# Attention denominators of a graph transformer layer: one row per head, inverted on 16 rows and spread to the channels by TensorE

### Which function is being tuned?

```python
xn = layernorm(x)                                   # x: 1250 x 512
h = layernorm(xn) * gamma + beta
mean = segment_sum(h[src], dst) / max(degree, 1)    # 21250 edges
gnn = relu(mean @ W_l.T + b_l + h @ W_r.T) + xn
q, k, v = relu(xn @ Wq.T), relu(xn @ Wk.T), xn @ Wv.T        # 16 heads of 32 channels
vk = einsum('nhc,nhd->hcd', [v, 1], k)              # the appended 1 gives the denominators
a = einsum('nhd,hcd->nhc', q, vk)
mix = (a[..., :-1] / (a[..., -1:] + 1e-15)) @ W_proj.T + b_proj
x1 = x + gnn + mix
y = layernorm(x1)
# product-key experts: 8 heads of 256 channels, 2 x 256 keys, 16 best of each half,
# 16 best of their sums; down- and up-rows by the sum of the two indices
s0, s1 = l2norm(layernorm_affine(y @ Wq_ffn.T + bq)) halves @ l2norm(keys).T
fs, fi = top16(top16(s0) + top16(s1))
out = x1 + sum over (h, k) of gelu(y . down[fi]) * softmax(fs) * up[fi]
```

### What was edited?

The denominators are now made with one row per head: the key sums stand in `Kc`, with 16 columns for each of four channel groups, so four accumulating products give 16x125 numbers. ScalarE copies 16x125, VectorE inverts them in place in a step of its own (`invert`), which in an iteration stands right behind the norms and ahead of the one-hots. TensorE spreads the inverses to the 128 channels of each group with a constant matrix `Eh` (`spread`), behind the queries of tile i + 2 in an iteration and at three places of the prologue. VectorE's multiplication reads the spread inverses from PSUM. GpSimd makes the constants for `Kc` and `Eh` at the start. (The declaration of the semaphores `inverted` and `den_spread` is left out below.)

```diff
--- before.py
+++ after.py
@@ -89,7 +89,7 @@
         dp = arena[:, 20584:21096]
-        den, projS = dp[:, 0:4 * T].rearrange("p (g t) -> p g t", g=4), dp[0:T, :]
+        den, projS = dp[0:16, 0:T], dp[0:T, :]
         fs = arena[0:T, 21096:21224].rearrange("p (h r) -> p h r", h=H)
@@ -97,7 +97,8 @@
         icol = arena[:, 27496:27496 + NC + GROUPS_MAX * GC].bitcast(U32)
-        Kb = arena[:, 27832:28344].rearrange("p (g c) -> p g c", g=4)
+        Eh = arena[0:16, 27832:28344].rearrange("p (g c) -> p g c", g=4)
+        Kc = arena[:, 18336:18400].rearrange("p (g h) -> p g h", g=4)
         bq3 = arena[0:65, 28344:29368].bitcast(BF16)
@@ -336,6 +337,11 @@
                 step(nc.gpsimd.memset(bmask[32 * b:32 * b + 32, 32 * b:32 * b + 32], 1.0))
+            step(nc.gpsimd.memset(Kc[:, :, :], 0.0))
+            for b in range(4):
+                step(nc.gpsimd.memset(Kc[32 * b:32 * b + 32, :, :].rearrange("p g h -> p (g h)")[:, b::20], 1.0))
+            step(nc.gpsimd.tensor_copy(Eh.rearrange("p g (b c) -> p (g b) c", b=4),
+                                       ident[0:16, 0:16].unsqueeze(2).to_broadcast([16, 16, 32])))
             for ap, value in ((ones[:, :], 1.0), (minus_half[:, :], -0.5), (zero16[:, :], 0.0), (onesb[:, :], 1.0)):
@@ -553,7 +559,7 @@
                 act.wait_ge(x1_ready, m + 1)
-                nc.scalar.activation(den, ps[:, bank, 0:4 * T].rearrange("p (g t) -> p g t", g=4), ACT.Copy,
+                nc.scalar.activation(den, ps[0:16, bank, 0:T], ACT.Copy,
                                      bias=EPS_DEN).then_inc(den_out, 1)
@@ -854,12 +860,15 @@
 
-            def attend(m, need, done):
+            def invert(m):
                 dve.wait_ge(den_out, m + 1)
+                nc.vector.reciprocal(den, den).then_inc(inverted, 1)
+
+            def attend(m, bank=7):
+                dve.wait_ge(den_spread, m + 1)
                 dve.wait_ge(q_loaded, m * 16 + 16)
-                k = done(nc.vector.reciprocal(den, den))
-                need(k)
-                nc.vector.tensor_tensor(pin, qm, den, ALU.mult).then_inc(pin_ready, 1)
+                nc.vector.tensor_tensor(pin, qm, ps[:, bank, 0:4 * T].rearrange("p (g t) -> p g t", g=4), ALU.mult)\
+                    .then_inc(pin_ready, 1)
 
@@ -986,7 +995,8 @@
                     norms_out(n)
-
+                if ahead is not None:
+                    invert(ahead)
                 dve.wait_ge(wh_ready, i + 1)
@@ -1013,7 +1023,7 @@
                     add_neighbours(ahead, need, done)
-                    attend(ahead, need, done)
+                    attend(ahead)
 
@@ -1082,20 +1092,23 @@
                 dve.wait_ge(attn_ready, 1)
-                nc.vector.tensor_tensor(Kb[:, :, :], ksum[:, :].unsqueeze(2).to_broadcast([128, 4, 128]),
-                                        bmask[:, :].unsqueeze(1).to_broadcast([128, 4, 128]), ALU.mult)\
+                nc.vector.tensor_tensor(Kc[:, :, :], Kc[:, :, :], ksum[:, :].unsqueeze(2).to_broadcast([128, 4, 16]),
+                                        ALU.mult)\
                     .then_inc(attn_ready, 1)
                 nc.vector.tensor_tensor(Mb[:, :, :], ps[:, 5, :].rearrange("p (g c) -> p g c", g=4),
                                         bmask[:, :].unsqueeze(1).to_broadcast([128, 4, 128]), ALU.mult)\
                     .then_inc(attn_ready, 1)
                 add_neighbours(2, need, done, x1[:, 2, :])
-                attend(0, need, done)
+                invert(0)
+                attend(0, 6)
                 sum_up(0, need, done)
                 norm_x1(0, True)
+                invert(1)
                 center_weights(3, need, done)
-                attend(1, need, done)
+                attend(1, 5)
                 sum_up(1, need, done)
-                attend(2, need, done)
+                invert(2)
+                attend(2, 5)
                 sort_scores(0, 0)
@@ -1272,8 +1285,14 @@
                 for g in range(4):
-                    last = nc.tensor.matmul(ps[:, bank, T * g:T * g + T], Kb[:, g, :], qm[:, g, :], start=True, stop=True)
+                    last = nc.tensor.matmul(ps[0:16, bank, 0:T], Kc[:, g, :], qm[:, g, :], start=(g == 0), stop=(g == 3))
                 last.then_inc(den_ps, 1)
+
+            def spread(m, bank=7):
+                pe.wait_ge(inverted, m + 1)
+                for g in range(4):
+                    last = nc.tensor.matmul(ps[:, bank, T * g:T * g + T], Eh[:, g, :], den, start=True, stop=True)
+                last.then_inc(den_spread, 1)
 
@@ -1335,7 +1354,7 @@
                 else:
-                    pe.wait_ge(den_out, 3)
+                    pe.wait_ge(pin_ready, 4)
                 for b in range(4):
@@ -1345,6 +1364,8 @@
                 queries(n, 2)
+                if cur is None:
+                    spread(2, 5)
                 if p is not None:
@@ -1402,6 +1423,7 @@
                 last.then_inc(mixed_ps, 1)
+                spread(0, 6)
                 pe.wait_ge(mixed_ready, 1)
@@ -1410,7 +1432,10 @@
                 transpose_y(0)
-                head(0)
+                pe.wait_ge(yT_ready, 1)
+                queries(0, 0)
+                spread(1, 5)
+                queries(0, 1)
                 project(1)
@@ -1440,6 +1465,8 @@
                     head(n2)
+                if m is not None:
+                    spread(m)
 
```

More of the change, by code:

```diff
@@ L199, in build @@
         q_spilled = [sem(f"q_spilled{u}") for u in range(2)]
-        attn_ready = sem("attn_ready")
+        attn_ready, inverted, den_spread = map(sem, "attn_ready inverted den_spread".split())
         p_high, p_middle, p_low, index_step = map(sem, "p_high p_middle p_low index_step".split())
```

### What does the profiler show before the change?

How to read it: one execution, slowest core, us unless ns; L and a number is a source line. 1 busy time by engine, 2 the same in 40 slices (tenths; PEclk the granted TensorE clock), 3 DMA queues, 4 the chain that set the end, 5 groups by cost and what they waited for, 6 DMA issues and landing times.

```text
span 1049.5 us, 14295 instructions
## 1 busy us (share of the span) xinstructions
PE 866.0 (83%) x4095; PEld 529.2 (50%) x4095; DVE 803.6 (77%) x2686; ACT 318.6 (30%) x643; POOL 400.5 (38%) x481
## 2 busy tenths in 40 slices
PE   2999999999698989978889889789789798692404
PEld 1444656566346455545545555555556465461303
DVE  5785281010379378998998999999989999999993
ACT  1223101011134542252442423522513525334020
POOL 3453253423041645454554554553453522221000
PEclk9999999999999998988988889889889788796656
DMA  9633755645430224324324324333243200000000
GB/s 212 248 129 113 244 159 168 206 131 193 169 110 1 91 91 120 101 91 120 114 91 136 131 85 133 125 96 125 91 119 102 91 1 11 1 11 1 11 0 10
DMA packets 30017, 109.67 MB, mean 104 GB/s; under 512 B 4056, under 2 KB 7500, under 8 KB 28532
## 3 DMA queue, kind: packets, MB, share of 16 engines
q0 software_dynamic: 14400, 70.79, 21.6%
q1 hardware_dynamic: 14494, 37.09, 10.8%
q10 hardware_dynamic: 1046, 0.87, 0.4%
HBM read 94.65 MB, written 14.08 MB: 104 GB/s over the span
## 4 chain that ended last, share of the span: by engine, by line
DVE 40%; PE 35%; issue 14%; DMA 4%; POOL 3%; DVEq 2%; POOLq 1%; ACT 1%; ACTq 0%
PE ps L1156 12%; PE ps L1284 6%; DVE arena L912 5%; DVE side L911 5%; DVE side L907 4%; PE ps L1383 4%; DVE side L916 4%; DVE side L919 4%; PE ps L1187 3%; PE ps L1231 3%; DVE GT L1025 3%; DVE arena L972 2%; DVE arena L967 2%; DMA arena<-planes,islot 2%; POOL arena L388 2%
## 5 line engine op out<-in xcount | busy, mean ns | idle before, releaser
L388 POOL DMA_INDIRECT arena<-planes,islot x180 | 200.4, 1113 | 119.9 <-PE ps L1187 59.2
L1284 PE MATMUL ps<-wbig,yT 128*125 128x512 f32 x320 | 151.6, 619 | 2.6 <-ACT yT L566 2.6
L1187 PE MATMUL ps<-arena 128*128 128x512 bf16 x540 | 132.9, 387 | 0.0
L1156 PE MATMUL ps<-wbig,arena 128*125 128x512 f32 x240 | 111.4, 615 | 3.8 <-issue 2.2
L1319 PE MATMUL ps<-knT,side 128*125 128x256 f32 x320 | 90.4, 432 | 16.5 <-ACT side L587 16.5
L1284 PEld LDWEIGHTS ps<-wbig,yT 128*125 128x125 f32 x320 | 61.2, 197 | 73.1 <-issue 69.7
L1383 PE MATMUL ps<-arena 128*128 128x32 f16 x630 | 61.8, 287 | 37.9 <-issue 30.1
L838 DVE TENSOR_TENSOR arena<-iotaN,ecol 128x768 f16 x30 | 30.6, 1067 | 74.5 <-PE ps L1187 57.0
L1319 PEld LDWEIGHTS ps<-knT,side 128*125 128x125 f32 x320 | 66.9, 215 | 36.1 <-ACT side L587 19.6
L1383 PEld LDWEIGHTS ps<-arena 128*128 128x128 f16 x630 | 61.0, 235 | 43.5 <-issue 35.3
L597 ACT ACTIVATE arena<-ps 125x512 f32<-125x512 f32 x80 | 46.8, 595 | 97.0 <-PE ps L1319 88.7
(11 more groups left out here) (218 smaller groups left out, 1591.2 us busy)
## 6 DMA issues: line engine op xcount, KB each, us to landing
wbig<-in_w_ffn SPq DMA_DIRECT2D x5, 1024.0 KB, 13.7
wbig<-in_w_first SPq DMA_DIRECT2D x4, 1024.0 KB, 18.7
planes<-arena SPq DMA_DIRECT2D x10, 375.0 KB
arena<-planes,islot POOLq DMA_INDIRECT x180, 5.1
x_kept<-arena SPq DMA_DIRECT2D x10, 250.0 KB
arena<-R_kept SPq DMA_DIRECT2D x10, 250.0 KB
arena<-x_kept SPq DMA_DIRECT2D x10, 250.0 KB
arena<-q_kept SPq DMA_DIRECT2D x10, 250.0 KB, 10.0
```

The source lines that it names most:

```text
L388: nc.gpsimd.indirect_dma_start(rows[:, u, :], None, planes[:, :], bass.IndirectOffsetOnAxis(ap=islot[:, s, u:u + 1], axis=0)).then_inc(row ...
L1156: last = nc.tensor.matmul(ps[0:T, bank, :], lhs[:, k, :], w[:, k, :], start=(k == 0), stop=(k == KC - 1))
L1187: last = nc.tensor.matmul(ps[:, 7, :], d_ap, rows[:, u, D * j:D * j + D], start=False, stop=False, skip_group_check=True)
L1284: nc.tensor.matmul(ps[0:T, j % 2, :], yT[:, k, :], WqT[:, j, k, :], start=(k == 0), stop=False)
```

### How long did it take before?

| | before |
| --- | --- |
| median of 3 runs, us | 1051.24 |
| lowest and highest, us | 1045.63, 1054.22 |
| profiled execution: its time, its span, us | 1051.3, 1049.5 |
| mean granted TensorE clock | 0.887 |
| TensorE matmul busy, us | 866.0 |
| VectorE busy, us | 803.6 |
| ScalarE busy, us | 318.6 |
| GpSimd busy, us | 400.5 |
| chain that ended last, share by engine | DVE 40%, PE 35%, issue 14% |

### Faster or slower?

Change in run time: +0.6%.

| | before | after |
| --- | --- | --- |
| median, us (20 runs each) | 1049.13 | 1055.68 |
| lowest and highest, us | 1045.63, 1054.22 | 1052.50, 1061.29 |
| ratio to before, 95% interval | | 1.006, 1.0047 to 1.0072 |
| profiled execution: its time, its span, us | 1051.3, 1049.5 | 1052.5, 1050.7 |
| TensorE matmul busy, us | 866.0 | 874.8 |

A ratio is estimated from all executions of both kernels, so it can differ a little from the quotient of the two medians. The changed kernel is 6.5 us slower, although VectorE works 27 us less. Tiles are counted here by iteration: tile 4 is the stretch of iteration 4, which the earlier trace rows show, and the first tile is that of iteration 0.

A forecast was written before the change was run, and what follows sets the result against it. It took a serial chain as the bound: VectorE from sort to one-hots, then expert-weight matmuls, then VectorE's reduction into GT. Terms: +5.6 - 2.3 + 2.2 = +5.5 us, to 1056.7 us, expected between 1050.5 and 1062.

The forecast's parts named there:

- The removed reciprocal: Loop, VectorE: the old 3.27 us reciprocal runs inside the expert-weight matmul window; taking it away only lengthens VectorE's wait.
- The seventh tile: Loop's last tile: VectorE goes straight on to a sort, so 3.27 - 0.93 = 2.3 us are won.
- The price of the new inversion: VectorE ahead of the one-hots: 16x125 reciprocal, about 0.93 us by a line through 8 and 500 columns.
- A term that was sized a little high: Six loop tiles followed by the wait: the new inversion lies on the chain, 6 x 0.93 = +5.6 us.
- the spread is free: TensorE in the loop: the spread, 1.13 us, falls into 3.46 us of idle time and costs nothing.
- The forecast's rival: Loop, lower clock: late queries' products, spread no longer fits; seven tiles 1.13 us each, 1065 us; over 1% slower: chance 0.09.
- The prologue: Spreads of tiles 1 and 2 in TensorE's queue delay first scores and first sort: two times 1.13, +2.2 us.
- What was counted as nothing: More constants at the start and the smaller key matrix: counted as no cost.

### Why was the prediction right?

**The main cause.** The changed kernel takes 1055.68 us against 1049.13 us, 6.5 us or 0.6% more (ratio 1.0047 to 1.0072). The change took a 3.27 us reciprocal on VectorE out of a stretch in which VectorE would otherwise wait, and put a 0.92 us one into the stretch on which everything waits, ahead of the one-hots that release the expert-weight matmuls. With this inversion cut to one column in the seven tiles of the loop, and all else as changed, the ratio to the kernel before fell to 1.0011 (0.9993 to 1.0029), and the stretch from the norms to the reduction of the expert weights from 14.55 us to 13.79 us (13.81 us before the change). Where a tile's time is given below, it is this stretch.

**The removed reciprocal was worth nothing in six tiles of seven.** The prediction said that it ran while TensorE worked on the expert weights (6.23 us), after which VectorE waited another 0.65 us. This is shown: VectorE's wait there grew to 3.96 us. With the inversion of 128x500 put back behind the spread it took 3.27 us again, the wait was 0.66 us, and the stretch was as long as with a one-column inversion, 13.79 us. That kernel took 1054.8 us (ratio 1.0042, 1.0022 to 1.0062), which by time alone is not told apart from the changed kernel; what it shows, its trace shows. The seventh tile, where a sort follows directly, was forecast to win 2.3 us and won 2.51 us.

**The price of the new inversion.** A straight line between two durations of the same instruction (0.20 us for 8 columns, 3.27 us for 500) gave 0.93 us for 125; it took 0.92 us. The fewer rows bought nothing by themselves, the fewer columns did: on 16 rows one column took 0.14 us and 125 took 0.92 us, 6.3 ns a column; on 125 to 128 rows 8 columns took 0.20 us and 500 took 3.27 us, 6.2 ns a column. The Trainium skill, on the page "VectorE: DVE Perf Modes" under "Why `tensor_reduce` can't reduce along partition axis", calls each of the 128 partition lanes an independent pipeline that streams along the free dimension; the traces agree, with these two prices.

**A term that was sized a little high.** The forecast counted the inversion's whole duration in each of six tiles, +5.6 us. On the chain it cost 0.74 to 0.82 us in four of them, because the next instruction began before it ended (at 0.84 us after its start). In the first tile, which lost 0.54 us, it cost nothing of its own: with one column in place of 125 that tile took 14.82 us, as with the whole inversion (14.81 us). The trace's total for the six, 5.8 us, is so near to the forecast only because one tile lost 2.13 us, which the sum had not counted. That part of the agreement is luck.

**A step that held in four tiles of six: the spread is free.** The prediction read 3.46 us of idle time on TensorE ahead of the expert weights in one tile and took it for all. In four of the six tiles the spread did fall into such a gap: in one of them the stretch took 14.52 us with the spread cut to one column and 14.55 us with the whole one. In the first tile the gap had been only 0.56 us at a granted clock of 1.00, the expert weights began 0.34 us after the last one-hot, and the spread's 1.08 us is what delayed them: with it cut to one column the tile took 14.48 us instead of 14.81 us. By time alone the cut of the loop's spreads is not told apart from the changed kernel (ratio 1.0055, 1.0031 to 1.0079).

**The forecast's rival, seen in single tiles.** The rival was that at a lower granted clock the queries' products last until the one-hots are ready, so that the spread no longer fits into TensorE's idle time. In the tile of iteration 2 the clock was granted at 0.50 and 0.52 (the 1.2 GHz level) between 535 and 545 us, and the expert weights began 1.49 us after the last one-hot; 1.08 us of that was the spread, the rest the late queries. The traces of the runs show such tiles too: with the inversion moved behind the spread the expert weights of two tiles were 2.91 us and 0.86 us late (granted clock 0.50 and 0.58 in the first of them, 0.50 in the 5 us ahead of the second), and with the loop's spreads cut those of one tile were 0.97 us late (0.50 and 0.53). The other five traces show no such tile. The rival priced this at seven tiles and 8 us; it does not set the result. The Trainium skill, on "TensorE: Matmul & The Clock Gate" under "What's actually happening", describes a gate between these two levels, with half rate as the resting state and the full one released by activity. Here the levels agree; between 530 and 535 us, right before the half-rate stretch, TensorE had been busy for 2.90 us, against 3.63 us in the trace of the kernel before, where the clock stayed at 1.00.

**The prologue.** Two spreads of 1.13 us each in TensorE's queue ahead of the first scores were to cost 2.2 us. The first sort came 2.20 us later, counted from the end of the first part of the queries. With both cut to one column it came 1.55 us earlier than in the changed kernel, and the ratio was 1.004 (1.0025 to 1.0056), which overlaps with that of the changed kernel; with both tripled 4.14 us later, and the ratio rose to 1.0118 (1.0095 to 1.014).

**What was counted as nothing.** The constants delay TensorE's first transposes from 6.11 us to 7.63 us, but GpSimd's step of the first norm waits for a DMA until 15.13 us before the change and 15.66 us after it, so that most of that delay has room to vanish. With the loop's inversion and the prologue's spreads both cut to one column, the ratio was 0.9994 (0.9976 to 1.0012): no third cost shows, though one of up to about 2 us is not excluded.

**What stays open.** With 0.78 us for the slow tile, as in its neighbours, the terms give 4.4 - 2.5 + 2.2 = 4.1 us (an estimate from the two traces); as traced they give 5.5 us; the medians differ by 6.5 us, with an interval from 4.9 to 7.6 us. How often the half-rate case comes in other executions was not counted beyond the eight traces. Two more things move between traces of kernels that do not differ there: the stretch from the first attention product to the end of the first part of the queries took 22.94 to 25.16 us in the seven traces with this change in them, and 22.91 us in the one of the kernel before; and some one-hots were slow in one to five tiles (see the last section). Whether the change makes either more frequent was not tested, so the last one or two microseconds are not assigned.

### What carries over to other kernels?

Before an operation is made cheaper, see what its engine waits for directly afterwards: if that wait ends by another engine, the saving turns into waiting, and the place of the new, shorter operation decides the result. Ahead of the instruction that releases the other engine, even a small operation costs its time, although the engine's own total falls (here by 27 us). Behind that instruction it might be free; here only the long inversion was tried there, and the short one was not. Price a change by each stretch with its own next wait: the shorter inversion cost time in most tiles and won some in the seventh, and its spread cost in the prologue and in the first tile but in few of the others. An idle gap read in one tile says nothing of the others until they are read too.

### What did the hardware show besides?

One of the three instructions that build the one-hots of a tile (128x768, f16) took 1.77 us instead of 0.95 us in some tiles. The kernel before, and then the changed kernel, in the same tile:

```profile
709.22 3.52 DVE L838 TENSOR_TENSOR arena<-iotaN,ecol 128x768 f16 x3 [1.82 <-issue]
```

```profile
711.73 2.70 DVE L844 TENSOR_TENSOR arena<-iotaN,ecol 128x768 f16 x3 [1.84 <-issue]
```

Of the six tiles of the loop four were slow in the trace of the kernel before, one in that of the changed kernel, three in each of the two traces with the short inversion and five in each of the other four. VectorE is on the chain there, so each costs 0.82 us: one against five is 3.3 us between two traces. The cause was not tried, nor whether it depends on the change. It is one reason why the two profiled spans differ by 1.2 us and the medians by 6.5 us.
